# Gated delta rule on one core: block-wise merging of the triangular inverse, a narrower recurrence, and a head's first two projections moved between the merging products

**Profile.** One profiled execution on the slowest core, in us unless ns is written; L12 is line 12 of the kernel. 1 busy time (PEld: TensorE's weight loads), 2 busy tenths in 40 slices (PEclk: granted clock), 3 DMA queues, 4 the chain that ended last, 5 costly groups with the idle time before them and its releaser, 6 DMA issues. The chain is left out here.

```text
span 1740.9 us, 27074 instructions
## 1 busy us (share of the span) xinstructions
PE 1467.9 (84%) x10172; PEld 988.4 (57%) x10172; DVE 1061.8 (61%) x2457; ACT 668.3 (38%) x1321; POOL 636.5 (37%) x1037
## 2 busy tenths in 40 slices
PE   6899898899699969675999999999999987696872
PEld 4555554555366645234676657665776576564662
DVE  4666767665344445684777777777777731346543
ACT  3344444433222215542544554555445431122112
POOL 3110101000000000126866786768666871101443
PEclk7899999999899989898999999999999976798996
DMA  2000000000202011412044213432343113511454
GB/s 66 1 1 1 14 25 1 26 1 13 73 13 77 25 49 75 127 43 49 22 82 86 65 36 72 86 65 40 67 85 77 28 25 73 167 49 43 107 121 134
DMA packets 222483, 96.33 MB, mean 55 GB/s; under 512 B 165865, under 2 KB 211090, under 8 KB 222354
## 3 DMA queue, kind: packets, MB, share of 16 engines
q1 hardware_dynamic: 216978, 82.02, 19.8%
q0 software_dynamic: 5376, 12.59, 2.9%
HBM read 62.89 MB, written 31.69 MB: 54 GB/s over the span
## 5 line engine op out<-in xcount | busy, mean ns | idle before, releaser
L1911 DVE SCALAR_TENSOR_TENSOR carried_x<-d_prep,k_cw,carried_x 128x511 f32<-128x511 f32 (+2 forms) x288 | 214.5, 746 | 23.7 <-ACT carried_x L1761 16.7
L1887 POOL TENSOR_TENSOR d_blk<-d_blk,k_small 64x30 f32<-64x30 f32 (+4 forms) x360 | 202.2, 562 | 28.2
L1883 POOL TENSOR_TENSOR k_small<-d_blk 64x30 f32<-64x30 f32 (+4 forms) x360 | 192.1, 534 | 27.3
L1565 PE MATMUL d_prep<-k_hT,k_w 128*128 128x512 f32 x384 | 188.7, 615 | 15.9 <-DVE carried_x L1911 5.2
L605 DVE TENSOR_REDUCE a_top<-a_turn 128x4 f32<-128x512 f32 (+3 forms) x240 | 148.6, 651 | 54.2 <-PE a_turn L243 40.6
L466 ACT ACTIVATE a_probs<-a_acc 128x896 f32<-128x896 f32 x128 | 116.2, 916 | 110.0 <-PE a_acc L282 76.6
L1596 PE MATMUL d_prep<-d_kq 128*128 128x256 f32 x384 | 102.6, 408 | 49.3 <-DVE d_AT L1954 27.1
L528 POOL TENSOR_SCALAR a_stack<-a_parts 128x64 bf16<-128x64 bf16 x128 | 29.2, 262 | 241.8 <-DVE a_parts L590 241.8
L1596 PEld LDWEIGHTS d_prep<-d_kq 128*128 128x128 f32 x384 | 68.9, 196 | 84.3 <-DVE d_AT L1954 39.5
L1761 ACT ACTIVATE carried_x<-d_prep,k_cw 128x512 f32<-128x512 f32 x96 | 66.0, 687 | 125.2 <-PE d_prep L1565 124.9
L1565 PEld LDWEIGHTS d_prep<-k_hT,k_w 128*128 128x128 f32 x384 | 68.1, 197 | 76.8 <-issue 53.1
(11 more groups left out here) (357 smaller groups left out, 3299.0 us busy)
## 6 DMA issues: line engine op xcount, KB each, us to landing
d_alpha<-mid_alpha SPq DMA_DIRECT2D x48, 256.0 KB, 4.2
mid_x<-carried_x POOLq DMA_DIRECT2D x8, 512.0 KB, 3.4
carried_x<-mid_x SPq DMA_DIRECT2D x8, 512.0 KB, 3.9
mid_gate<-p_gate SPq DMA_DIRECT2D x4, 768.0 KB, 3.4
mid_v<-k_wide SPq DMA_DIRECT2D x4, 768.0 KB, 3.6
d_v_h<-mid_v SPq DMA_DIRECT2D x12, 256.0 KB, 6.6
d_gate_h<-mid_gate SPq DMA_DIRECT2D x12, 256.0 KB, 5.3
mid_a_blk<-d_AT SPq DMA_DIRECT2D x48, 64.0 KB, 2.4
```

The costliest lines, as they stand in the source:

```text
L1565: last = nc.tensor.matmul(PB[f % 2][:], w[:, n % 2, i, k, :], hT[:, k, b * T:(b + 1) * T], start=k == 0, stop=k == CK - 1)
L1883: nc.gpsimd.tensor_tensor(pr, blk[:, 0:t, t:t + 1].broadcast_to([lanes, t, m]), blk[:, t:t + 1, t + 1:BLK].broadcast_to([lanes, t, m]), AL ...
L1887: nc.gpsimd.tensor_tensor(blk[:, 0:t, t + 1:BLK], blk[:, 0:t, t + 1:BLK], pr, ALU.subtract).then_inc(subst, 1)
L1911: ins = nc.vector.scalar_tensor_tensor(dst, PB[f % 2][:, 0:T - j], cw[:, n % 2, f % 2, TAPS - 1 - j:TAPS - j], dst, ALU.mult, ALU.add)
```

**Starting point.**

| | before |
|---|---|
| median of three runs | 1738.49 us (1736.69 to 1739.8) |
| profiled execution | 1742.73 us, its span 1740.9 us |
| PE busy | 1467.9 us, 84% |
| DVE busy | 1061.8 us, 61% |
| ACT busy | 668.3 us, 38% |
| POOL busy | 636.5 us, 37% |
| DVE convolution taps, L1911 | 288 of 746 ns, 214.5 us busy |
| transfers of a head's blocks, median to landing | into DRAM from AT 2.1 us, the 256 KB load for GpSimd 3.4 us, back 2.2 and 2.3 us (64 KB each) |
| granted TensorE clock, 860 to 1160 us | 1.00 |
| granted TensorE clock, 1400 to 1460 us | 0.69 |

**Reference program.**

```python
def short_conv(x, w):                      # 4 taps along the tokens, then silu
    xp = jnp.pad(x, ((0, 0), (K - 1, 0), (0, 0)))
    y = xp[:, 0:T, :] * w[:, 0]
    for i in range(1, K):
        y = y + xp[:, i:i + T, :] * w[:, i]
    return jax.nn.silu(y)

def step(S, inp):                          # scanned over the tokens of a head
    qt, kt, vt, gt, bt = inp
    S = S * jnp.exp(gt)
    delta = (vt - kt @ S) * bt
    S = S + kt[:, None] * delta[None, :]
    return (S, qt @ S)

q, k, v = short_conv(x @ Wq, cq), short_conv(x @ Wk, ck), short_conv(x @ Wv, cv)
q, k = l2norm(q), l2norm(k)                # for each head
beta = sigmoid(x @ Wb); g = -exp(A_log) * softplus(x @ Wa + dt_bias)
o = gated_delta_rule(q, k, v, g, beta)
```

**Modification.** Level 2 no longer multiplies whole 128x128 matrices that are zero outside the blocks, but the 32x32 blocks alone, and L and U are filled in place: the blocks land in them straight from DRAM, and the transposes that made U from L are replaced by further small products. Of the lower-left and upper-right pieces only those that are read later are made. The signs move: GpSimd no longer negates (two passes fewer), ScalarE writes the turned copy of the blocks, and R is formed with the other sign. The returns are issued in three groups in the order of need, between them the spreading of the next head's blocks and its load. In the recurrence S is the weight of one product for keys and queries, R the weight of the solve; both results lie turned and are copied by ScalarE and turned back by TensorE. The projections 0 and 1 of the next head go into the merging, two of the others into each of the steps 0 to 2, none into step 3; they are issued in halves. The scan of the decays moves from step 0 to the end of the recurrence.

```diff
+        U, L, X2 = (kept.wide[:].rearrange("p (n t c) -> p n t c", n=3, t=TILES)[:, n, :, :] for n in range(3))
...
-            def gather_blocks(n):
+            def exchange(n, m):
+                sp.wait_ge(subst, STEPS * (n + 1))
+                if n:
+                    sp.wait_ge(rest_back, 48 * n)
+                sp.dma_start(u_blk.rearrange("j c s t -> (j c) (s t)"), blk[:].rearrange("p s t -> p (s t)")).then_inc(u_out, 16)
                 sp.wait_ge(turned_l, n + 1)
                 sp.dma_start(l_blk.rearrange("j c s t -> (j c) (s t)"), blkT[:].rearrange("p s t -> p (s t)")).then_inc(l_out, 16)
-                sp.wait_ge(inverted, n + 1)
-                sp.dma_start(u_blk.rearrange("j c s t -> (j c) (s t)"), blk[:].rearrange("p s t -> p (s t)")).then_inc(u_out, 16)
+                if m < D_H:
+                    spread_blocks(m)
+                if n:
+                    sp.wait_ge(solved, CH * n)
+                else:
+                    sp.wait_ge(zeroed, 2)
+
+                def back(tile, blocks, j, done):
+                    sp.dma_start(tile[q4[j], :, q4[j]], blocks[j, :, :, :].rearrange("c s t -> s c t")).then_inc(done, 16)
+
                 sp.wait_ge(l_out, 16 * n + 16)
-                if n:
-                    sp.wait_ge(l2_e, BATCH * n)
-                else:
-                    sp.wait_ge(zeroed, 3)
                 sp.sem_inc(sp_carrier)
-                for j in range(NB):
-                    r = slice(BLK * j, BLK * (j + 1))
-                    sp.dma_start(L32[r, :, r], l_blk[j, :, :, :].rearrange("c s t -> s c t")).then_inc(l_back, 16)
+                back(L, l_blk, 0, l_back)
+                back(L, l_blk, 2, l_back)
                 sp.wait_ge(u_out, 16 * n + 16)
-                for j in range(NB):
-                    r = slice(BLK * j, BLK * (j + 1))
-                    sp.dma_start(U32[r, :, r], u_blk[j, :, :, :].rearrange("c s t -> s c t")).then_inc(u_back, 16)
+                back(U, u_blk, 1, u_back)
+                back(U, u_blk, 3, u_back)
+                if m < D_H:
+                    load_blocks(m)
+                back(L, l_blk, 1, rest_back)
+                back(U, u_blk, 2, rest_back)
+                back(U, u_blk, 0, rest_back)
...
             for n in range(2):
                 load_gate(n)
-            load_decays(1, range(2))
             spread_blocks(0)
-            load_decays(1, range(2, BATCH))
+            load_blocks(0)
+            load_decays(1, range(BATCH))
             load_weights(2)
-            gather_blocks(0)
-            load_decays(2, range(2))
-            spread_blocks(1)
...
+            def project_half(n, f, k):
+                b, i = f // 2, f % 2
+                if k == 0:
+                    if f == 0 and n >= 2:
+                        pe.wait_ge(w_in[n % 2], 64 * (n // 2))
+                    if f >= 2:
+                        pe.wait_ge(conved, 8 * n + f - 1)
+                    elif n:
+                        pe.wait_ge(attn, 8 * n)
+                last = nc.tensor.matmul(PB[f % 2][:], w[:, n % 2, i, k, :], hT[:, k, b * T:(b + 1) * T], start=k == 0, stop=k == CK - 1)
+                if k == CK - 1:
+                    last.then_inc(proj, 1)
+
...
             def turn_past(n, c):
                 pe.wait_ge(fqT_ready, (CH - 1) * n + c)
-                nc.tensor.transpose(DB[:, P:2 * P], fqT[:], ident[:]).then_inc(fq_turned, 1)
+                for i in range(2):
+                    last = nc.tensor.transpose(DB[:, (2 + i) * P:(3 + i) * P], fqT[:, i * P:(i + 1) * P], ident[:])
+                last.then_inc(fq_turned, 1)
+
+            def turn_eps(n, c):
+                pe.wait_ge(epsT_ready, CH * n + c + 1)
+                nc.tensor.transpose(LB[1][:, 1, :], epsT[:], ident[:]).then_inc(eps_turned, 1)
 
...
             def level2_x(n, i):
+                b = ORDER[i]
                 if i == 0:
-                    pe.wait_ge(l_back, 16 * NB * (n + 1))
+                    pe.wait_ge(l_back, 32 * (n + 1))
                 pe.wait_ge(k_ready, BATCH * n + i + 1)
-                times(ORDER[i], AT[:, n % 2, :, :], L32).then_inc(x2, 1)
-
...
-            def level2_l(n, i):
+                for c in range(CH):
+                    for j in (0, 2):
+                        last = nc.tensor.matmul(LB[b][q4[j + 1], c, q4[j]], AT[q4[j], n % 2, b * CH + c, q4[j + 1]], L[q4[j], b * CH + c, q4[j]], start=True, stop=True)
+                last.then_inc(x2, 1)
+
+            def level2_lu(n, i):
+                b = ORDER[i]
                 if i == 0:
-                    pe.wait_ge(u_back, 16 * NB * (n + 1))
+                    pe.wait_ge(u_back, 32 * (n + 1))
                 pe.wait_ge(x2_e, BATCH * n + i + 1)
-                times(ORDER[i], U32, X2).then_inc(l2, 1)
-
...
-            def level2_u(n):
+                pe.sem_inc(carrier)
+                for c in range(CH):
+                    last = nc.tensor.matmul(LB[b][q4[1], c, q4[0]], U[q4[1], b * CH + c, q4[1]], X2[q4[1], b * CH + c, q4[0]], start=True, stop=True)
+                last.then_inc(l2, 1)
+                for c in range(CH):
+                    for j in (0, 2):
+                        last = nc.tensor.matmul(LB[b][q4[j], c, q4[j + 1]], X2[q4[j + 1], b * CH + c, q4[j]], U[q4[j + 1], b * CH + c, q4[j + 1]], start=True, stop=True)
+                last.then_inc(u2, 1)
+
+            def level3(n):
+                pe.wait_ge(rest_back, 48 * (n + 1))
                 for i, b in enumerate(ORDER):
                     pe.wait_ge(l2_e, BATCH * n + i + 1)
-                    for c in range(CH):
-                        last = nc.tensor.transpose(LB[b][:, c, :], L[:, b * CH + c, :], ident[:])
-                    last.then_inc(u2, 1)
-
...
                 for i, b in enumerate(ORDER):
                     pe.wait_ge(x3_e, BATCH * n + i + 1)
+                    pe.wait_ge(u2_e, BATCH * n + i + 1)
                     pe.sem_inc(carrier)
                     for c in range(CH):
                         last = nc.tensor.matmul(LB[b][0:H, c, H:P], X3[H:P, b * CH + c, 0:H], U[H:P, b * CH + c, H:P], start=True, stop=True)
                     last.then_inc(u3, 1)
...
+                        turn_keys(m, ORDER[:2])
+                    turn_keys(m, ORDER[2:3])
+                if form:
+                    sum_squares(q, 1)
                 if 1 <= m:
                     turn_out(m - 1, CH - 1)
-                if q < D_H:
+                if form:
                     correlate(q, 0)
-                    sum_squares(q, 1)
                     correlate(q, 1)
-                if 0 <= m < D_H:
+                    turn_sums(q, 1)
+                if invert:
                     turn_keys(m, ORDER[3:])
-                if q < D_H:
-                    turn_sums(q, 1)
+                if form:
                     for f in range(2, 8):
                         correlate(q, f)
-                if 0 <= m < D_H:
+                if ahead:
+                    project(q + 1, 0)
+                    project_half(q + 1, 1, 0)
+                if invert:
                     for i in range(BATCH):
                         level2_x(m, i)
+                if ahead:
+                    project_half(q + 1, 1, 1)
+                if invert:
                     for i in range(BATCH):
-                        level2_l(m, i)
-                    level2_u(m)
+                        level2_lu(m, i)
                     level3(m)
...
                 for c in range(CH):
+                    fill = ahead and c < CH - 1
                     if c:
                         pe.wait_ge(s_ready, (CH - 1) * n + c)
-                        for b in range(BATCH):
-                            last = nc.tensor.matmul(LB[0][:, b, 0:D_V], kq[:, n % KQ_BUFS, 0, b, c * P:(c + 1) * P], S[:, b, :], start=True, stop=True)
-                        last.then_inc(from_k, 1)
                         if (CH - 1) * n + c > 1:
                             pe.wait_ge(fs_ready, (CH - 1) * n + c - 1)
                         for b in range(BATCH):
-                            last = nc.tensor.matmul(DB[32 * b:32 * b + 32, 0:P], S[:, b, :], kq[:, n % KQ_BUFS, 1, b, c * P:(c + 1) * P], start=True, stop=True)
+                            last = nc.tensor.matmul(DB[32 * b:32 * b + 32, 0:2 * P], S[:, b, :], kq[:, n % KQ_BUFS, :, b, c * P:(c + 1) * P], start=True, stop=True)
                         last.then_inc(from_q, 1)
                         turn_out(n, c - 1)
-                    if ahead:
-                        project(n + 2, 2 * c)
+                    if fill:
+                        project_half(n + 2, 2 * c + 2, 0)
+                    if c == CH - 1 and n + 1 < D_H:
+                        turn_keys(n + 1, ORDER[:1])
                     if c:
                         turn_past(n, c)
+                    if fill:
+                        project_half(n + 2, 2 * c + 2, 1)
+                    if c == CH - 1:
+                        if n + 1 < D_H:
```

(177 more changed lines are left out.)

61 lines of the change are left out of this document (24 added, 37 removed).

**Outcome.** The kernel now needs 2.8% more time.

The changed kernel takes 1789.94 us (median of four runs, 1784.03 to 1790.91) against 1739.14 us for the kernel before: slower, ratio 1.0277 with a 95% interval of 1.0256 to 1.0299. Forecast were 1718 us, 1696 to 1742. The profiled execution has a span of 1787.3 us, 46.4 us more than before.

What follows compares the result with a forecast made beforehand. The prediction took VectorE to set the period of the steady heads, though TensorE looks full. From 1738.5 us it took 16 for ten heads and 5 for the first and last: 1717.5, predicted as 1718 us, range 1696 to 1742.

Steps and rivals of the forecast that it cites:

- A head goes from 56.9 to 55.3 us: Steady heads, merging plus recurrence plus tail: period 55.3 us, a gain of 1.6 us a head, 16 us over ten.
- ScalarE's evictions: Merging: they end the stage about 12.3 us after the last weighting's end, 0.2 us longer than before.
- VectorE sets the period.: Steady heads: TensorE looks full, but VectorE sets the period, 56.9 us a head before the change.
- The recurrence takes 25.6 us.: Recurrence up to the last eps: 5.3+7.6+7.6+5.1 = 25.6 us with six 0.75 us VectorE taps a step, 0.8 less.
- The tail takes 17.4 us.: VectorE's tail: two convolutions (4.6 us) leave, the scan (5.0) enters, 1.4 us of waits vanish: 17.4 us, 1.0 less.
- 5 us for the first and the last head.: First and last head: block load 1.5 us earlier, merging 3 to 5 us shorter; 5 us gained, less two slower recurrences.
- ScalarE's copy of the blocks: First and last head: a 1.1 us ScalarE copy replaces GpSimd's two sign passes of 3.0 us.
- The rival, 1750 us by a late third group of returns.: Merging: third group lands behind the 256 KB block load, level 3 late, 1.6 us more a head; slower overall 0.20.

**Why the prediction was wrong.**

**The main cause: a pause that halves TensorE's clock.** In the change the returned blocks of a head are issued behind the four transfers that spread the next head's blocks, and these wait for the end of the weighting. So TensorE stands 1.7 to 2.1 us before the first 32x32 product of each steady head's merging. In seven of the nine steady heads its granted clock falls to 0.50 right behind that pause, in two behind a second one; in the head shown it stays there for 17 us, through the merging and the first projections of the recurrence. Level 3 takes 6.7 us there instead of 3.8. With the returns issued first, and nothing else changed, that pause is gone, the clock stays at 1.00 in the merging of seven of nine heads, and the kernel takes 1734.4 us instead of 1789.9 us. The Trainium skill tells of the same pattern in "TensorE: Matmul & The Clock Gate", section "HAM oscillation — how this bites in real kernels": a wait for a transfer in every round of a loop lets the clock drop, and each round starts slow. The waits in its example are about 3 to 5 us. This case's trace agrees with the pattern, at shorter waits: 0.50 from 1134 to 1151 us behind 2.05 us, and in each of the other eight steady heads 0.52 to 0.72 over 12 us of the merging.

**The two parts of that price.** With the pause filled by dense products, the four heads in which the clock held took 58.2 us, against 63.1 us in the changed kernel: 4.9 us a head are the clock's. Without the pause, six heads with the clock held took 55.9 us in the mean, so 2.3 us more are the wait itself. Together 7.2 us a head; the head grew by 5.8 us, so all the rest of the change gains 1.4 us. These 1.4 us are net of a second fall of the clock, in the tail, which none of the runs took away and whose price is open.

**"A head goes from 56.9 to 55.3 us": the step that failed.** The prediction had the pause: it put the first small product 5.2 us after the end of the last weighting, and it came 4.7 to 5.1 us after it. But it let ScalarE's evictions end the merging at 12.3 us and priced every product behind the pause at the full clock. That is the failed step: the merging took 16.9 us. With the pause filled and the clock held it took 13.4 to 14.0 us, so 1.1 to 1.7 of the 4.6 us missing are not the clock's. The profile before had two signs of what TensorE's clock can do: 0.69 from 1400 to 1460 us, and one tail in which a wait grew from 1.8 to 2.2 us, the clock fell to 0.50 and the head took 58.7 us.

**"VectorE sets the period."** Borne out in part. With the returns issued first and the clock held in the merging, TensorE was busy 46.3 us of a head of 55.7 us, where it had been busy 52.7 of 56.9 us: 6.4 us less of its work shortened the head by 1.2 us, to near the forecast 55.3. So the amount of TensorE's work didn't set the period. That VectorE did is not shown: it was busy 42.5 of those 55.7 us. In the kernel as changed, TensorE at the lower clock set the merging and the first step (busy 11.6 of 12 us, then 4.9 of 5).

**"The recurrence takes 25.6 us."** It took 26.9 us; with the clock held through the merging by dense products 24.5. The terms were sound, a little high.

**"The tail takes 17.4 us."** It took 19.3. The prediction counted the 5 us scan as work that fills waits, and missed an order: VectorE takes the first sums behind the scan, TensorE's next sums of squares wait for these (3.6 us a head), and the turning of the last output stands behind them, so that VectorE waits 2.5 us for it. TensorE's clock falls there too, and the sums of squares take 1.93 us instead of 1.06. With the sums ahead of the scan the tail took 18.4 us and the kernel 1775.0 us, though a pause of 3.7 us remained a little further on, with its fall of the clock. With the returns issued first and the sums ahead of the scan together, the kernel takes 1725.5 us, 0.9895 of the kernel before, inside the range that was forecast for the change.

**"5 us for the first and the last head."** Measured 2.4 and 9.2 us, 11.6 together. The mechanism was right, the size half of it: the last merging stood behind the substituted blocks for 7.1 us instead of 11.1, and from its first to its last product it took 10.6 us instead of 15.4. ScalarE's copy of the blocks, put at 1.1 us, took 2.0.

**The rival, 1750 us by a late third group of returns.** Not the main cause: TensorE waited for that group 2.2 us in all, in two heads, once for 1.8 us with the clock falling right behind it. It was the first group, and the clock, not the length of the wait. With the first pause filled the third group did come to matter: TensorE waited for it 7.4 us in seven heads, and the clock fell in the merging of three of them.

**What stays open.** Which pauses let the clock fall. With the first pause filled it still fell in five of nine heads, with the returns first in two of nine, with the sums ahead of the scan as well in two of nine. In all nine of these falls TensorE had paused, for 1.2 to 2.0 us, among the small and 64x64 products within the 3 us before or was still pausing; of the eighteen other heads one had such a pause, of 1.5 us. Where dense products stood among the small ones as well, a pause of 1.3 us left the clock alone. In the tail of the kernel before, pauses of 1.5 and 1.8 us between dense products left it alone in eight heads, and one of 2.2 us brought it down. A single set of small products in its dense merging, with no pause ahead of it, did not. So neither the length of a pause nor the thin work alone decides it; their shares were not separated. In the four falls with the returns issued first, what held TensorE up is not known either.

**What to carry to other kernels.**

A wait of two microseconds ahead of a stretch of small or narrow products can cost more by the clock that follows it than by its length: here 4.9 us against 2.3. Look at the granted clock stretch by stretch, not only at the idle time. Where transfers share an issuing queue, put those that an engine stands waiting for ahead of those that wait for a producer themselves; here that one order was worth 55.6 us. And when work is moved into an engine's tail, list what stands behind it in that engine's own order, not only its length: here a pause of 3.6 us and a second fall of the clock.

**What the runs showed that I had not expected.**

- 64 instructions of 32x32 in float32 (32 products) take 1.20 us at the full clock, where 32 instructions of 128x128 took 3.73 us. But the gain of the small ones can be given back: in the kernel before, one such set in place of a full one shortened the merging by 2.1 us and the kernel not at all (ratio 1.0006).
- Two operations of VectorE on 128x16 took 1.57 and 0.88 us in that run against 0.47 and 0.17 us before. They ran beside GpSimd's two sign passes and ended 0.02 to 0.03 us after them; the change itself has no such passes.
- With dense filler the executions of one kernel spread over 20 us (1765.66 to 1785.24), where the kernel before, beside it, spreads over 5. The fastest had a mean granted clock of 0.905, the others 0.896 to 0.901; that the clock makes the spread is not shown.
